# Parts of the weight ternarization moved from VectorE to GpSimd, and a weight's column sums formed by additions on GpSimd

## The chip, the cores and the metric

The kernel runs on one core of one Trainium2 chip. The metric is the time of one execution on the device, in microseconds (us), as the median of several runs. Five engines work side by side, each on its own queue of instructions in order: TensorE (PE in the profile) for matrix products, VectorE (DVE), ScalarE (ACT), GpSimd (POOL) and SyncE (SP), which here only issues transfers. They meet through semaphores: an instruction adds to one when it is done, and another engine waits for a value.

## What is computed

The input x is 2 batches of 2048 tokens with 512 features. A feed-forward block, an attention of rank one and the same feed-forward block again are each added to it. Cut to what matters:

```
def ternarize_weights(w):
    gamma = jnp.mean(jnp.abs(w))
    return jnp.sign(jnp.round(w / (gamma + EPS))) * gamma

def bitlinear(x, w):                       # x and w enter as their quantized values
    xn = layer_norm(x)
    return jnp.einsum('bsd,od->bso', absmax_quant(xn), ternarize_weights(w))

h = gelu(bitlinear(x, w_fc))               # 512 -> 2048
y = bitlinear(h, w_proj)                   # 2048 -> 512

x = x + 0.5 * ffn(layernorm(x))
x = x + attention(layernorm(x))
x = x + 0.5 * ffn(layernorm(x))
```

A ternary weight is -1, 0 or 1: 1 where w is above half its mean magnitude, -1 where it is below minus that. Both weights are 512 by 2048 and arrive as 32-bit numbers. The thresholds need the mean over a whole weight, so nothing can be ternarized before all of it is loaded and summed. The layer norm of h is put behind the second product: its scale is applied to the product, and its mean is subtracted by way of the column sums of the second ternary weight (`Tsum`, one row repeated on all 128 partitions).

## The kernel before

The tokens are handled in tiles of 512 (four groups of 128), 8 tiles per feed-forward pass, so 16 tiles in all. A tile has 16 steps (called blocks `b` or steps `s`): a step is one group of 128 tokens by one quarter (512) of the 2048 hidden columns. Tile 0 runs its steps quarter by quarter: steps 0 to 3 use quarter 0 of the first weight, steps 4 to 7 quarter 1, and so on. So the weights can be made ternary quarter by quarter while the first products run.

One step goes through the engines like this. PE makes the first product into a bank `H` (`fc0`, line 588, 8 matmuls, in tile 0; line 596 in the later tiles, where a Strassen-like scheme with 7 products per 8 replaces it). ACT applies gelu (`gelu`, line 888, into a ring `gf` of three buffers in `scratch`), rounds to a high half in f16 (`high`, line 896) and takes the square sums for the variance (`square`, line 903). DVE makes the low half (`hidden`, line 1144: gelu value times a scale minus the high half, both operands in SBUF). SP turns both halves by a transposing transfer (line 356). PE multiplies them by the second ternary weight (`proj`, line 647, 8 matmuls), five steps later in tile 0 (`LAG` is 6). `gelu(s)` waits until the low half and the square of step s-3 are done, since they read the buffer it overwrites, and `fc0(s)` waits for `gelu(s-2)`.

What is done around this in tile 0:

- DVE sums magnitudes of the first weight with ACT's help; PE adds over partitions (line 803); DVE forms the two thresholds (lines 1534, 1536) and makes quarter 0 ternary in four chunks of 128x512 (`ternary`: a mask by line 1492, f32 to f16, and a comparison minus the mask by line 1494, f32 to fp8). `fc0(0)` uses each chunk as it comes.
- DVE then sums one part of the second weight (`abs_sum_p(2)`, line 1550) and makes quarter 1 ternary in one piece (128x2048). ACT sums parts 0, 1 and, after step 0, part 3 (line 976).
- In step 1 DVE forms the thresholds of the second weight (lines 1566 to 1572, after PE's line 811) and makes its quarter 0 ternary. The other quarters follow in steps 3, 5, 7, 9 and 11; the last three take their mask from ACT (`sign`, line 990; `ternary_signed`, line 1503).
- In step 15, ahead of `fc0(15)`, PE multiplies a matrix of ones by all 16 chunks of the ternary second weight (line 818, 16 matmuls into bank `HG`), and DVE copies the column sums to `Tsum` (line 1581).
- From step 12 on DVE forms the weight blocks that tile 1 needs (`make_blocks`, lines 1397 to 1404), and between them the inputs of tile 1 (`low_F`, line 1124; `row_F`, line 1107; `sum_rows`, lines 1114 to 1119). In tile 1 it seeds bank `HG` (`seed_c12`, line 1132) for a product of PE.
- GpSimd has little to do in tile 0: constants, four casts (line 562), loads of x (line 422, each a transfer of 512 KB), and `rows_F` (lines 436 to 457, a chain of operations on 128x2 values). Behind tile 0 it runs `post(0)` and `post(1)` (lines 479 to 491), which need all sums of gelu and of squares and give the scales by which DVE adds the second product to x (line 1152).

```
            for c in range(DC):
                ternary(0, wf_st[:, c, 0:D], wf_quarter(0)[:, c // 2, c % 2, :], low16[:, 0, :], tern_f)
...
            abs_sum_p(2)
            ternary_f(D, D)
            dve.wait_ge(scal, 5)
```

The order of the work on every engine is written out by hand in the program; nothing is reordered later.

Of the kernel before, what the change touches and what calls it, by code (L numbers as in the profile page):

```python
# [52 lines left out]
def macaron_kernel(nc, x, WT, W, b, wfT, wpT, out):  # L53
# [24 lines left out]
    with ExitStack() as ctx:  # L78
# [82 lines left out]

        low16 = SB[:].rearrange("p j d -> p (j d)").bitcast(F16).rearrange("p (s d) -> p s d", d=D)
# [3 lines left out]

        ut = region(4104, 2048, F16).rearrange("p (r h d) -> p r h d", r=4, h=2)
# [73 lines left out]
        tern_f, tern_p = sem("tern_f"), sem("tern_p")  # L241
        tsum_ready, tsum_saved = sem("tsum_ready"), sem("tsum_saved")

# [160 lines left out]
        def _(pool):  # L404
# [88 lines left out]
            def load_WT(c):  # L493
                if c == 0:
                    pool.wait_ge(tern_f, 7)
                pool.dma_start(WT_st[:, c, :], WT_v[:, c, :]).then_inc(s_WT[c // 2], 16)
# [63 lines left out]
            for i in range(SUB):  # L560
                pool.wait_ge(ln_v["F"], i + 1)
                nc.gpsimd.tensor_copy(hl0[:, 0, i, 0:D], (vb if i < 2 else ub)[:, i % 2, :]).then_inc(ln_hi["F"], 1)
            pool.wait_ge(s_wp[3], 16)
            load_x(2)
            load_x(3)
            rows_F(1)
# [3 lines left out]
            pool.wait_ge(tern_p, 4)  # L570
            nc.gpsimd.memset(hlA[:, 0, :, D:D + 2], 1.0).then_inc(one_set, 1)
# [8 lines left out]
        def _(pe):  # L580
            def fc0(s):
                i, j = sub_quarter(0, s)
                wait(pe, gelu_done, s - 1)
                pe.wait_ge(x0_saved, i + 1)
                for c in range(DC):
                    pe.wait_ge(tern_f, c + 1 if j == 0 else DC + j)
                    for h in range(2):
                        last = nc.tensor.matmul(H[s % 2][:], xT0[:, DC * h + c, i * P:(i + 1) * P],  # L588
                                                wf_quarter(j)[:, c // 2, c % 2, :],
                                                start=(c == 0 and h == 0), stop=(c == DC - 1 and h == 1))  # L590
                last.then_inc(h_ready, 1)
# [43 lines left out]
            def proj(n, s):  # L635
                i, j = sub_quarter(n, s)
                Q = STEPS * n + s
                u = SUB * n + i
                if n == 0:
                    pe.wait_ge(tern_p, j + 1)  # L640
                wait_turned_g(pe, Q)
                first, last_q = (j == 0, j == 3) if n == 0 else (s % 8 in (0, 1), s % 8 in (6, 7))
                if first and n > 0:
                    pe.wait_ge(a_read, u - 3 if u < 6 else u - 1)
                for f in range(4):
                    for h in range(2):
                        last = nc.tensor.matmul(A_of(u)[:], GT[:, Q % T_RING, 4 * h + f, :], wp[:, 4 * j + f, :],  # L647
                                                start=(first and f == 0 and h == 0),
                                                stop=(last_q and f == 3 and h == 1))
                last.then_inc(proj_done, 1)  # L650
# [156 lines left out]
            def first(b):  # L807
                if b == 4:
                    pe.wait_ge(abs_act, 5)
                    pe.wait_ge(abs_dve, 4)  # L810
                    nc.tensor.matmul(A[0][:, 0:4], ones32[:], absum[:, 1, 0:4], start=True, stop=True
                                     ).then_inc(total_ready, 1)
                if b == 6:
                    pe.wait_ge(scal, 6)
                if b == 15:
                    pe.wait_ge(tern_p, 4)
                    for c in range(FB):
                        last = nc.tensor.matmul(HG[:], ones16[:], wp[:, c, :], start=(c == 0),
                                                stop=(c == FB - 1))
                    last.then_inc(tsum_ready, 1)  # L820

            tile(0, False, False, first)
            for n in range(1, 2 * NT):
                tile(n, n <= NT, NT - 1 <= n < 2 * NT - 1, drain=n == 2 * NT - 1)
                if n in (NT - 2, NT + 2):
                    rows(n // NT, n)
# [3 lines left out]
        def _(act):  # L830
# [110 lines left out]
            def tile0(hooks):  # L941
                for s in range(STEPS):
                    gelu(0, s)
                    high(0, s)
                    square(0, s)
                    hooks(s)
                    rows(0, s, False, False, True)

# [30 lines left out]
            def sign(k):  # L979

                if k > 0:
                    act.wait_ge((tern_f, tern_p)[k - 1], (DC + 3, 3)[k - 1])
# [30 lines left out]
            def first(b):  # L1013
                if b == 0:
                    abs_sum_p(3)
# [28 lines left out]
        def _(dve):  # L1044
# [466 lines left out]
            def ternary_p(i):  # L1511
                ternary(1, wp_st[i // 2][:, 4 * (i % 2):4 * (i % 2) + 4, :], wp[:, 4 * i:4 * i + 4, :], low16, tern_p)
# [26 lines left out]
            for c in range(DC):  # L1539
# [12 lines left out]

            abs_sum_p(2)
            ternary_f(D, D)
            dve.wait_ge(scal, 5)

            def first(b):
# [6 lines left out]
                if b == 1:  # L1564
# [9 lines left out]
                if b in (1, 5):  # L1574
                    ternary_p((1, 5).index(b))
# [81 lines left out]
```

## Time and profile before

| | |
|---|---|
| median of 3 runs | 1047.08 us (1046.64 to 1048.05) |
| the profiled execution | 1048.39 us, its span 1046.6 us |
| PE busy | 1021.1 us, 98% |
| DVE, ACT, POOL busy | 791.9, 745.5, 432.5 us |
| chain that ended last | PE 81%, DVE 6%, DMA 4%, POOL 3% |

The span is the part of the execution that the profiler saw, from its first to its last instruction; 1.79 us lie around it. PE is busy in nearly all of the span, so the way to read this profile is by the few stretches where PE waits or where it does work that could be left out. The whole change lies in the first 75 us.

### The profile page before, as it was taken

The page shows a single profiled execution, that of the slowest core. Times are in us where ns is not written, and L with a number is a line of the kernel's source. Part 1 is how long each engine was busy: PE and PEld are TensorE (multiplying, and loading weights), DVE is VectorE, ACT ScalarE, POOL GpSimd, SP SyncE. Part 2 cuts the span into 40 slices and gives each one's busy share as a digit, 9 for nine tenths or more (in the row PEclk, how much of TensorE's full clock was granted, in tenths as well). Part 3 has the DMA queues.
Part 4 walks back from the last instruction along what each step waited for, and adds up shares of the span by engine and source line. Part 5 has one row for each costly group of instructions (what it writes and reads, how often), then busy time and mean ns, then how long its engine had stood idle before and what let it go on. Part 6 is the DMA issues. An engine that isn't in the chain of part 4 may idle for free.

```text
span 1046.6 us, 16829 instructions
## 1 busy us (share of the span) xinstructions
PE 1021.1 (98%) x5178; PEld 483.5 (46%) x5178; DVE 791.9 (76%) x1423; ACT 745.5 (71%) x1633; POOL 432.5 (41%) x1118
## 2 busy tenths in 40 slices
PE   3999999999999999999999999999999999999998
PEld 1444544445454455544544544454444444444443
DVE  7989787887868678888688785788766767766645
ACT  6876787786868656687587685565877767766875
POOL 1537556463627336444173133254422334333310
PEclk9999999999999999999999999999999999999999
DMA  9675868588657757666557587576566767755764
GB/s 361 121 135 114 177 121 166 94 157 164 132 111 140 143 98 150 105 113 117 95 110 123 92 159 113 122 164 129 114 137 124 142 130 131 148 104 111 139 128 111
DMA packets 436777, 139.80 MB, mean 134 GB/s; under 512 B 425936, under 2 KB 425936, under 8 KB 436176
## 3 DMA queue, kind: packets, MB, share of 16 engines
q1 hardware_dynamic: 430560, 123.00, 61.0%
q0 software_dynamic: 4576, 15.73, 6.0%
q8 instruction: 41, 0.67, 0.3%
q14 instruction: 48, 0.39, 0.1%
q10 hardware_dynamic: 1552, 0.01, 0.1%
HBM read 25.17 MB, written 8.39 MB: 32 GB/s over the span
## 4 chain that ended last, share of the span: by engine, by line
PE 81%; DVE 6%; DMA 4%; POOL 3%; issue 3%; ACT 1%; SPq 1%; DVEq 0%; POOLq 0%; ACTq 0%
PE A L647 35%; PE H L596 17%; PE HY L596 8%; PE S L691 7%; PE HG L596 4%; PE S L665 3%; PE H L588 2%; DMA Gacc<-WT 2%; DMA X<-wfT 1%; PE SQ L665 1%; PE SQ L762 1%; DVE scratch L1305 1%; DVE scratch L1144 1%; DVE X L1152 1%; ACT xT L976 1%
## 5 line engine op out<-in xcount | busy, mean ns | idle before, releaser
L647 PE MATMUL A<-wp,scratch 128*128 128x512 fp8e4 x1984 | 468.1, 379 | 0.8 <-DVE X L1152 0.5
L647 PEld LDWEIGHTS A<-wp,scratch 128*128 128x128 f16 x1984 | 193.6, 98 | 236.2 <-issue 2.2
L1144 DVE SCALAR_TENSOR_TENSOR scratch<-scratch,kap 128x512 f16<-128x512 f32 x256 | 191.1, 747 | 102.7 <-ACT scratch L896 101.5
L596 PE MATMUL H<-wf,xT 128*128 128x512 fp8e4 x960 | 227.3, 379 | 2.2 <-DMA xT<-scratch 1.0
L896 ACT ACTIVATE scratch<-scratch,kap 128x512 f16<-128x512 f32 x256 | 184.8, 722 | 8.3
L903 ACT ACTIVATE scratch<-scratch 128x512 fp8e4<-128x512 f32 x256 | 157.5, 615 | 0.0
L596 PEld LDWEIGHTS H<-wf,xT 128*128 128x128 f16 x960 | 92.7, 98 | 111.8 <-DVE HG L1132 3.3
L596 PE MATMUL HY<-wf,xT 128*128 128x512 fp8e4 x480 | 123.2, 379 | 0.0
L479 POOL TENSOR_TENSOR g_half<-g_tot 128x8 f32<-128x8 f32 x31 | 9.1, 295 | 271.3 <-ACT scratch L903 271.3
L888 ACT ACTIVATE scratch<-scratch,hscale 128x512 f32<-128x512 f32 x60 | 43.3, 721 | 107.5 <-DVE scratch L1138 107.4
L888 ACT ACTIVATE scratch<-HY,hscale 128x512 f32<-128x512 f32 x60 | 41.0, 683 | 79.2 <-PE HY L596 79.2
L691 PE MATMUL S<-U,qT 128*128 128x512 f16 x384 | 88.1, 379 | 0.0
L888 ACT ACTIVATE scratch<-H,hscale 128x512 f32<-128x512 f32 x76 | 51.6, 679 | 43.2 <-PE H L596 37.2
L1124 DVE TENSOR_TENSOR scratch<-scratch 128x512 f16<-128x512 f32 (+1 forms) x90 | 69.7, 774 | 8.9 <-ACT scratch L864 8.9
L596 PEld LDWEIGHTS HY<-wf,xT 128*128 128x128 f16 x480 | 46.7, 98 | 54.3
L888 ACT ACTIVATE scratch<-HG,hscale 128x512 f32<-128x512 f32 x60 | 41.0, 684 | 33.6 <-PE HG L596 33.6
L1138 DVE TENSOR_TENSOR scratch<-H,E 128x512 f32<-128x512 f32 x60 | 41.4, 689 | 29.9 <-PE H L596 28.0
L596 PE MATMUL HG<-wf,xT 128*128 128x512 fp8e4 x240 | 61.6, 379 | 0.0
L864 ACT ACTIVATE scratch<-scratch 128x512 f16<-128x512 f32 (+1 forms) x90 | 61.6, 685 | 0.0
L691 PEld LDWEIGHTS S<-U,qT 128*128 128x128 f16 x384 | 37.6, 98 | 45.3 <-issue 0.2
L1152 DVE SCALAR_TENSOR_TENSOR X<-A,cP,X 128x512 f32<-128x512 f32 x60 | 44.8, 746 | 15.2 <-POOL nmc L491 12.3
L443 POOL TENSOR_TENSOR pA<-stA 128x2 f32<-128x2 f32 (+1 forms) x15 | 7.2, 481 | 109.2 <-DVE stA L1050 109.2
(270 smaller groups left out, 1486.1 us busy)
## 6 DMA issues: line engine op xcount, KB each, us to landing
out<-X SPq DMA_DIRECT2D x32, 256.0 KB, 2.5
X<-x POOLq DMA_DIRECT2D x14, 512.0 KB, 5.0
X<-wfT SPq DMA_DIRECT2D x4, 1024.0 KB, 9.7
scratch<-scratch SPq DMA_TRANSPOSE x256, 3.2
qT<-WT POOLq DMA_DIRECT2D x12, 256.0 KB, 3.9
Gacc<-WT POOLq DMA_DIRECT2D x12, 256.0 KB, 3.9
X<-wpT SPq DMA_DIRECT2D x2, 1024.0 KB, 15.8
scratch<-wpT SPq DMA_DIRECT2D x2, 1024.0 KB, 20.1
```

Of the source, the lines that this page charges most:

```text
L596: last = nc.tensor.matmul(dst[:], xT_block(G // 2, rows, h, c), wf[:, G % 2, block, c, :], start=start and c == 0 and h == 0, stop=False, ...
L647: last = nc.tensor.matmul(A_of(u)[:], GT[:, Q % T_RING, 4 * h + f, :], wp[:, 4 * j + f, :], start=(first and f == 0 and h == 0), stop=(las ...
L665: last = nc.tensor.matmul(g[:, a:w], hlA[:, l, s, m * P:(m + 1) * P], hlA[:, r, s, m * P + a:m * P + w], start=(s == 0 and i == 0), stop=( ...
L691: last = nc.tensor.matmul(S0[:], qT[:, DC * l + c, s * P:(s + 1) * P], U[:, 0, r, c, :], start=(c == 0 and i == 0), stop=(c == DC - 1 and ...
L864: nc.scalar.activation(hl_part(i, 0), fv[:, at:at + w], ACT.Copy).then_inc(ln_hi["F"], 1)
L888: nc.scalar.activation(gf[:, Q % G_RING, :], src, ACT.Gelu, scale=hscale[:, 0:1], accum_out=g_sum[:, n % 2, i, j:j + 1]).then_inc(gelu_don ...
L896: nc.scalar.activation(GP[:, Q % P_RING, 0:D], gf[:, Q % G_RING, :], ACT.Copy, scale=kap[:, 0:1]).then_inc(hi_done, 1)
L903: nc.scalar.activation(dump, gf[:, Q % G_RING, :], ACT.Square, saturate=False, accum_out=g_sq[:, n % 2, i, j:j + 1]).then_inc(sq_done, 1)
L1124: V.tensor_tensor(hl_part(i, 1), fv[:, at:at + w], hl_part(i, 0), ALU.subtract).then_inc(ln_lo["F"], 1)
L1138: V.tensor_tensor(gf[:, Q % G_RING, :], H[G % 2][:], E5[:], ALU.add).then_inc(c22_made, 1)
L1144: V.scalar_tensor_tensor(g[:, D:2 * D], gf[:, Q % G_RING, :], kap[:, 0:1], g[:, 0:D], ALU.mult, ALU.subtract).then_inc(lo_done, 1)
L1152: V.scalar_tensor_tensor(X[:, row, :], A_of(SUB * n + i)[:], cP[:, i:i + 1], X[:, row, :], ALU.mult, ALU.add).then_inc(a_read, 1)
```

## The change

GpSimd takes four chunks of 128x512 off DVE: the last chunk of quarter 0 and the last two of quarter 1 of the first weight, and the last chunk of quarter 0 of the second weight. It makes each with three instructions: two masks (`tensor_scalar`, below and above the thresholds, f32 to f16) and their difference (`tensor_tensor`, f16 to fp8). DVE makes the other chunks; those of quarter 1 now come before its sums of magnitudes, of which it takes part 3 over from ACT. The second weight's first ternary piece moves from step 1 to step 0 of DVE. ACT takes the square of a step of tile 0 two steps later. The column sums of the second weight are formed by GpSimd adding its four quarters (128x2048 each, three additions into f16) and PE multiplying ones by the 4 chunks of the result behind tile 0, instead of by all 16 chunks ahead of `fc0(15)`.

```
+        tsum16 = Gacc[:, 0:2, :].rearrange("p c d -> p (c d)").bitcast(F16).rearrange("p (c d) -> p c d", d=D)
+        low_g, high_g = region(7176, 256, F16), region(7432, 256, F16)
@@ GpSimd
+            def ternary_g(k, j, src, dst):
+
+                if k > 0:
+                    pool.wait_ge(tern_g, k)
+                ts(low_g, src, theta[:, j, 1:2], None, ALU.is_lt).then_inc(mask_g, 1)
+                ts(high_g, src, theta[:, j, 0:1], None, ALU.is_gt).then_inc(mask_g, 1)
+                pool.wait_ge(mask_g, 2 * k + 2)
+                tt(dst, high_g, low_g, ALU.subtract, saturate=False).then_inc(tern_g, 1)
+
+            pool.wait_ge(thr_f, 2)
+            ternary_g(0, 0, wf_st[:, DC - 1, 0:D], wf_quarter(0)[:, 1, 1, :])
+            for c in range(2):
+                ternary_g(1 + c, 0, wf_st[:, 2 + c, D:2 * D], wf_quarter(1)[:, 1, c, :])
             pool.wait_ge(s_wp[3], 16)
             load_x(2)
             load_x(3)
+            pool.wait_ge(thr_p, 3)
+            ternary_g(3, 1, wp_st[0][:, 3, :], wp[:, 3, :])
+            pool.wait_ge(tern_g, 4)
             rows_F(1)
             rows_F(2)
             pool.wait_ge(tern_p, 2)
             load_x(4)
             pool.wait_ge(tern_p, 4)
+            pool.wait_ge(tern_g, 4)
+            for j in range(1, 4):
+                if j > 1:
+                    pool.wait_ge(tsum_added, j - 1)
+                tt(tsum16, tsum16 if j > 1 else wp[:, 0:4, :], wp[:, 4 * j:4 * j + 4, :], ALU.add, saturate=False
+                   ).then_inc(tsum_added, 1)
@@ TensorE
-                if b == 15:
-                    pe.wait_ge(tern_p, 4)
-                    for c in range(FB):
-                        last = nc.tensor.matmul(HG[:], ones16[:], wp[:, c, :], start=(c == 0),
-                                                stop=(c == FB - 1))
-                    last.then_inc(tsum_ready, 1)
             tile(0, False, False, first)
+            pe.wait_ge(tsum_added, 3)
+            for c in range(4):
+                last = nc.tensor.matmul(HG[:], ones16[:], tsum16[:, c, :], start=(c == 0), stop=(c == 3))
+            last.then_inc(tsum_ready, 1)
@@ ScalarE
                     gelu(0, s)
                     high(0, s)
-                    square(0, s)
+                    if s >= 2:
+                        square(0, s - 2)
...
+                square(0, STEPS - 2)
+                square(0, STEPS - 1)
...
             def first(b):
-                if b == 0:
-                    abs_sum_p(3)
@@ VectorE
-            for c in range(DC):
+            for c in range(DC - 1):
                 ternary(0, wf_st[:, c, 0:D], wf_quarter(0)[:, c // 2, c % 2, :], low16[:, 0, :], tern_f)
...
+            ternary(0, wf_st[:, 0:2, D:2 * D], wf_quarter(1)[:, 0], low16[:, 0:2, :], tern_f)
             abs_sum_p(2)
-            ternary_f(D, D)
+            abs_sum_p(3)
             dve.wait_ge(scal, 5)
...
-                if b in (1, 5):
-                    ternary_p((1, 5).index(b))
+                if b in (0, 5):
+                    ternary_p((0, 5).index(b))
```

`ternary_p(0)` covers three chunks instead of four, and the waits of PE and ACT are set to the new counts.

GpSimd's queue at the start, before the change (row 562 is the last cast, 422 the loads of x, 443 the first operation of `rows_F`):

```order
L562 CAST scratch<-scratch 128x512 [waits ln_vF] x4
L422 DMA X<-x 128x1024 [waits wp_loaded3]
L422 DMA X<-x 128x1024
L443 TENSOR_TENSOR pF<-st 128x2 [waits ln_statF]
L444 TENSOR_TENSOR pF<-pF 128x2 [waits pool_step]
```

and with the change:

```order
L566 CAST scratch<-scratch 128x512 [waits ln_vF] x4
L572 TENSOR_SCALAR scratch<-X,theta 128x512 [waits thr_f]
L573 TENSOR_SCALAR scratch<-X,theta 128x512
L575 TENSOR_TENSOR wf<-scratch 128x512 [waits masks_by_gpsimd]
...
L426 DMA X<-x 128x1024 [waits wp_loaded3]
L426 DMA X<-x 128x1024
L572 TENSOR_SCALAR scratch<-X,theta 128x512 [waits tern_by_gpsimd,thr_p]
L573 TENSOR_SCALAR scratch<-X,theta 128x512
L575 TENSOR_TENSOR wp<-scratch 128x512 [waits masks_by_gpsimd]
```

The three instructions stand there three times ahead of the loads of x and once behind them; the additions of 128x2048 (line 596 of the changed program) come at the end of tile 0, ahead of `post(0)`.

DVE's queue from the thresholds of the first weight to the first ternary piece of the second, before the change:

```order
L1494 SCALAR_TENSOR_TENSOR wf<-X,theta,SB 128x512 [waits mask_ready]
...
L1550 TENSOR_REDUCE absum<-scratch 128x1 [waits wp_loaded2]
L1492 TENSOR_SCALAR SB<-X,theta 128x2048 [waits tern_f]
L1494 SCALAR_TENSOR_TENSOR wf<-X,theta,SB 128x2x1024 [waits mask_ready]
L1144 SCALAR_TENSOR_TENSOR scratch<-scratch,kap 128x512 [waits hi_done,scalars_chain]
L1144 SCALAR_TENSOR_TENSOR scratch<-scratch,kap 128x512 [waits hi_done]
L1566 TENSOR_REDUCE gam<-A 128x1 [waits total_ready]
...
L1492 TENSOR_SCALAR SB<-X,theta 128x2048 [waits tern_f,thr_p]
L1494 SCALAR_TENSOR_TENSOR wp<-X,theta,SB 128x2048 [waits mask_ready]
```

and with the change:

```order
L1525 SCALAR_TENSOR_TENSOR wf<-X,theta,SB 128x512 [waits mask_ready]
...
L1523 TENSOR_SCALAR SB<-X,theta 128x1024 [waits tern_f]
L1525 SCALAR_TENSOR_TENSOR wf<-X,theta,SB 128x1024 [waits mask_ready]
L1583 TENSOR_REDUCE absum<-scratch 128x1 [waits wp_loaded2]
L1583 TENSOR_REDUCE absum<-scratch 128x1 [waits wp_loaded3]
L1175 SCALAR_TENSOR_TENSOR scratch<-scratch,kap 128x512 [waits hi_done,scalars_chain]
L1600 TENSOR_REDUCE gam<-A 128x1 [waits total_ready]
...
L1523 TENSOR_SCALAR SB<-X,theta 128x1536 [waits tern_f,thr_p]
L1525 SCALAR_TENSOR_TENSOR wp<-X,theta,SB 128x1536 [waits mask_ready]
```

DVE has one pair of 128x512 less, half of the 128x2048 pair, a quarter of the last pair, and one reduction more; one low half (L1144) now comes behind the last pair.

## Rows read from the trace of the kernel before

**Rows 1.** The page, busy time of each engine over the span.

```profile
PE 1021.1 (98%) x5178; PEld 483.5 (46%) x5178; DVE 791.9 (76%) x1423; ACT 745.5 (71%) x1633; POOL 432.5 (41%) x1118
```

**Rows 2.** Waits of PE, 0 to 100 us: us in total, times, longest.

```profile
PE H L588 <- DVE wf L1494: 1.7, 4, 0.9
PE H L596 <- DVE HG L1132: 0.6, 1, 0.6
```

**Rows 3.** Chain that ended last, in order of time: start, us, what.

```profile
33.31 2.36 DVE wp L1494
35.72 1.90 PE A L647 x8
...
68.70 3.45 PE HG L818 x16
```

**Rows 4.** Timeline of DVE, 18 to 36 us: start, us, what.

```profile
18.28 0.48 DVE L1492 TENSOR_SCALAR SB<-X,theta 128x512 f16<-128x512 f32 x1
18.80 0.75 DVE L1494 SCALAR_TENSOR_TENSOR wf<-X,theta,SB 128x512 fp8e4<-128x512 f32 x1
...
23.98 2.29 DVE L1550 TENSOR_REDUCE absum<-scratch 128x1 f32<-128x2048 f32 x1
26.18 1.28 DVE L1492 TENSOR_SCALAR SB<-X,theta 128x2048 f16<-128x2048 f32 x1
29.77 1.41 DVE L1144 SCALAR_TENSOR_TENSOR scratch<-scratch,kap 128x512 f16<-128x512 f32 x2
31.48 0.16 DVE L1566 TENSOR_REDUCE gam<-A 128x1 f32<-128x4 f32 x1 [0.31 <-PE A L811]
...
31.99 1.28 DVE L1492 TENSOR_SCALAR SB<-X,theta 128x2048 f16<-128x2048 f32 x1
```

**Rows 5.** GpSimd's groups by form: line, shapes, count, busy us, mean ns of one.

```profile
L551 POOL TENSOR_SCALAR muT<-scratch 128x128 f16<-128x128 f16 x8 | 4.0, 532 | 0.1
L562 POOL CAST scratch<-scratch 128x512 f16<-128x512 f32 x4 | 2.4, 611 | 1.7 <-ACT scratch L836 1.5
```

**Rows 6.** Timeline of GpSimd and DVE at 39, 43, 376 and 658 us.

```profile
39.41 2.35 DVE L1494 SCALAR_TENSOR_TENSOR wf<-X,theta,SB 128x2048 fp8e4<-128x2048 f32 x1
39.52 2.32 POOL L445 TENSOR_SCALAR pF<-pF 128x2 f32<-128x2 f32 x1
43.41 0.19 POOL L450 TENSOR_SCALAR pF<-pF 128x2 f32<-128x2 f32 x1
375.73 0.53 POOL L551 TENSOR_SCALAR muT<-scratch 128x128 f16<-128x128 f16 x1
375.86 0.68 DVE L1107 TENSOR_SCALAR scratch<-X,rf,nbF 128x512 f32<-128x512 f32 x1
657.64 1.00 DVE L1107 TENSOR_SCALAR scratch<-X,rf,nbF 128x512 f32<-128x512 f32 x2
```

**Rows 7.** Busy time by stretch: PE, PEld, DVE, ACT, POOL, PE clock, DMA share, GB/s.

```profile
64.96:84.26 19.30, 19.28 (x90) 8.50 (x88) 19.09 (x27) 10.36 (x25) 6.90 (x19) 1.00 0.63 106
64.96:75.40 10.44, 10.44 (x50) 4.68 (x49) 10.37 (x12) 5.79 (x16) 0.14 (x2) 1.00 0.85 154
```

**Rows 8.** Timeline of GpSimd, DVE and PE: the loads of x, and 64 to 85 us.

```profile
26.91 1.33 POOL L422 DMA_DIRECT2D X<-x  x2 [13.58 <-DMA scratch<-wpT]
...
64.89 0.68 DVE L1124 TENSOR_TENSOR scratch<-scratch 128x512 f16<-128x512 f32 x1
...
76.15 0.68 DVE L1581 COPY Tsum<-HG 128x512 f32<-128x512 f32 x1
76.22 0.19 POOL L479 TENSOR_TENSOR g_half<-g_tot 128x8 f32<-128x8 f32 x1 [11.04 <-ACT scratch L903]
83.57 0.68 DVE L1132 TENSOR_TENSOR HG<-H,E 128x512 f32<-128x512 f32 x1
84.31 1.90 PE L596 MATMUL H<-wf,xT 128*128 128x512 fp8e4 x8
```

**Rows 9.** The page's DMA issues: the turning of the step's halves, us to landing.

```profile
scratch<-scratch SPq DMA_TRANSPOSE x256, 3.2
```

More of the change, by code:

```diff
@@ L241, in macaron_kernel @@
         tern_f, tern_p = sem("tern_f"), sem("tern_p")
+        tern_g, mask_g = sem("tern_by_gpsimd"), sem("masks_by_gpsimd")
         tsum_ready, tsum_saved = sem("tsum_ready"), sem("tsum_saved")
+        tsum_added = sem("tsum_added")
         u_chain, u_scale, u_hi, u_lo = (sem(n) for n in ("u_chain", "u_scale", "u_hi", "u_lo"))
@@ L494, in load_WT @@
                 if c == 0:
-                    pool.wait_ge(tern_f, 7)
+                    pool.wait_ge(tern_f, 6)
                 pool.dma_start(WT_st[:, c, :], WT_v[:, c, :]).then_inc(s_WT[c // 2], 16)
@@ L585, in fc0 @@
                 for c in range(DC):
-                    pe.wait_ge(tern_f, c + 1 if j == 0 else DC + j)
+                    if j < 2 and c >= (DC - 1, 2)[j]:
+                        pe.wait_ge(tern_g, c - DC + 2 if j == 0 else c)
+                    else:
+                        pe.wait_ge(tern_f, c + 1 if j == 0 else DC - 1 + j)
                     for h in range(2):
@@ L640, in proj @@
                     pe.wait_ge(tern_p, j + 1)
+                    if j == 0:
+                        pe.wait_ge(tern_g, 4)
                 wait_turned_g(pe, Q)
@@ L808, in first @@
                 if b == 4:
-                    pe.wait_ge(abs_act, 5)
-                    pe.wait_ge(abs_dve, 4)
+                    pe.wait_ge(abs_act, 4)
+                    pe.wait_ge(abs_dve, 5)
                     nc.tensor.matmul(A[0][:, 0:4], ones32[:], absum[:, 1, 0:4], start=True, stop=True
@@ L981, in sign @@
                 if k > 0:
-                    act.wait_ge((tern_f, tern_p)[k - 1], (DC + 3, 3)[k - 1])
+                    act.wait_ge((tern_f, tern_p)[k - 1], (DC + 2, 3)[k - 1])
                 else:
@@ L1511, in ternary_p @@
             def ternary_p(i):
-                ternary(1, wp_st[i // 2][:, 4 * (i % 2):4 * (i % 2) + 4, :], wp[:, 4 * i:4 * i + 4, :], low16, tern_p)
+                w = 3 if i == 0 else 4
+                ternary(1, wp_st[i // 2][:, 4 * (i % 2):4 * (i % 2) + w, :], wp[:, 4 * i:4 * i + w, :], low16[:, 0:w, :],
+                        tern_p)
             def abs_sum(c, a, w, k):
@@ L1563, in first @@
                                    sign16.rearrange("p (h c) d -> p h c d", h=2), tern_f)
-                if b == 1:
+                if b == 0:
                     dve.wait_ge(total_ready, 2)
```

## The prediction

> **What bounds the kernel now.** I first read the busy times: PE is busy for 98% of the span [rows 1], so a change can win only where PE waits or does work that can be left out, and it loses wherever it makes PE wait anew. Then the waits of PE in the first 100 us [rows 2], behind the loading, which is not touched: small ones for DVE's ternary chunks (1.7 us in four) and one of 0.6 us for DVE's seed of bank HG. The chain [rows 3] shows where the start ends: DVE's ternary piece of the second weight ends at 35.67, PE's first second-product starts at 35.72, and from there PE hardly pauses. So the front is set by DVE until 35.7 us. The chain also holds the 16 matmuls of the column sums, 3.45 us. The timeline of DVE [rows 4] gives the pieces of the front.
>
> The last view is DVE's busy time between 64.96 us, where the last ternary piece is done, and 84.26 us: 19.09 of 19.30 us [rows 7]. DVE runs without a real pause until its seed at 83.57, which PE awaits: it starts the product behind it at 84.31 [rows 8], 0.6 us late [rows 2]. So in this second stretch DVE, not PE, is the one that must not be held up. What delays DVE there delays PE by as much.
>
> **What one GpSimd instruction costs.** No row shows a comparison or an addition of this size. A small one takes 0.19 us [rows 6], a cast of 512 elements from f32 to f16 0.611, and a multiplication of 128 elements 0.532 [rows 5]. The cast gives (0.611 - 0.19)/510 = 0.83 ns per element beyond the fixed part, the multiplication (0.53 - 0.19)/126 = 2.7 ns. A mask of 512 elements lies between 0.61 us (it is f32 to f16, like the cast) and 0.19 + 1.38 = 1.57 us (it has arithmetic, like the multiplication). I take the middle, 1.1 us, as each row shares one trait. The additions and subtractions read two tensors. At the cast's rate for each stream that is 1.66 ns per element: 1.04 us for 512 and 0.19 + 3.4 = 3.6 us for 2048. I take these, since the cast is the row with the larger tensor; the ends for 2048 elements are 1.9 us (one stream) and 5.7 us (the multiplication's rate), for 512 they are 0.61 and 1.57.
>
> The Trainium skill has a measured price for one of them: GPSIMD Engine Reference, section 3.1, gives 4497 ns for an addition of 2048 elements in f32. No run here shows it; by it the sum below would be 2.7 us more.
>
> **Who stops whom.** At 39.52 GpSimd's small operation takes 2.32 us instead of 0.19, and it ends just behind DVE's comparison of 39.41 that takes 2.35 [rows 6]. So GpSimd stands still while DVE runs an instruction with two operands in SBUF, and gets in between it and the next one. The other direction shows once: DVE's operation at 375.86 takes 0.68 us instead of 0.50, beside GpSimd's multiplication of 375.73 to 376.26 [rows 6]. I take it that whichever started first holds the other up until its end. GpSimd's operations before were too short for this to matter; the new ones are longer than DVE's own.
>
> The Trainium skill says the same of this direction, as a rule against the change: SBUF — State Buffer, section "Who interferes with whom", has the two engines share a pair of ports as an exclusive lock, held for a whole instruction, for DVE instructions with two SBUF inputs or in a two-port mode. One row agrees with its 0.18 us; a rival below stands for its being wrong.
>
> **The front.** Without GpSimd the new path of DVE from 18.28 us is: three chunk pairs of 0.48 + 0.75 [rows 4], 3.7; the pair of 128x1024, 0.75 + 1.28 between the prices of 512 [rows 4] and 2048 (1.28 and 2.35 [rows 4, 6]), 2.0; two reductions of 2.2 from start to start (23.98 to 26.18 [rows 4]), 4.4 (part 3, which ACT did, is the second); one low half, 0.7; from the total at 31.48 to the mask at 31.99 0.5; the pair of 128x1536, 1.0 + 1.8; gaps 0.3. It ends at 32.8. The first low half, ready at about 29.9 in that case, needs 3.2 us for its turning [rows 9], so PE could start at 33.1: 2.6 us earlier than now. ACT is not in the way, as it has 1.9 us of sums less and its first squares later.
>
> With GpSimd the two alternate. The masks and comparisons of DVE are all of the kinds that exclude GpSimd, so behind each DVE instruction one of GpSimd's gets in. Behind D1 (mask) to D7 (mask of the wide pair) come seven of the nine instructions of the first three pieces, five masks and two subtractions. The other two run beside the reductions, which read one tensor and exclude nothing in these rows. Behind the last pair's two instructions come two masks, and the last subtraction must be done before PE starts. That is 7 masks and 3 subtractions on the path: 7 x 1.1 + 3 x 1.04 = 10.8 us. PE's start comes to 32.8 + 10.8 = 43.6 instead of 35.7: **+7.9 us** for the front. The ends are 10 x 0.61 = 6.1, so +3.2, and 10 x 1.57 = 15.7, so +12.8. The loads of x start behind the ninth instruction, about 34 us instead of 26.9 [rows 8]; their first reader is two low halves behind the last pair, so this costs nothing, the cover being the second weight's thresholds and pair. Moving one low half behind that pair costs nothing either: its turned result is needed two PE pieces (3.5 us) after the first.
>
> **The column sums.** PE has 12 matmuls of 128x512 less, 12/16 of 3.45, so 2.6 us. But they lie in the stretch in which DVE is the limit, and PE would only wait longer for the seed at 84.3. I count nothing. The three additions start when the last ternary piece is done. Each waits for at most one DVE instruction and then holds DVE for its length; DVE's work of that stretch has two SBUF operands nearly throughout. So DVE's run to the seed gets longer by the additions: 3 x 3.6 = **+10.8 us**. The ends are 5.7 and 17.1. PE waits for the sums behind tile 0, then for the weight blocks, then for the seed: all three within the same 10.8. Behind the seed nothing gives it back, since PE has almost no pause there.
>
> The squares two steps later put `post(0)` at most two squares (1.4 us) later. It then starts behind the additions, at about 64.96 + 0.6 + 10.8 + DVE's two in between, 2.0 = 78.4 in the old time against 76.22 [rows 8]: 2.2 later, less than the 10.8 by which all its readers move. It costs nothing; if the additions were free, this chain would be the next that is late.
>
> **Sum.** 7.9 + 10.8 = 18.7 us on the profiled execution's 1048.39 us gives 1067.1. The median of the runs is 1.3 us under that execution, so I forecast **1065.8 us**. The ends of both terms give +8.9 and +29.9, so 1056 to 1077.
>
> **Rivals.**
>
> *Rival 1: GpSimd does not hold DVE up.* For it: the one row in that direction is a stretch of 0.18 us. Against it: that row. Then GpSimd's own queue counts. Nine instructions from 18.3 take 6 x 1.1 + 3 x 1.04 = 9.7, the last piece 3.2 from the thresholds at about 30.4 (the path above less the last pair's 2.8), so PE starts at 33.6 (-2.1); the additions end 10.8 us behind the last piece, and four matmuls (0.9) later DVE can copy, at 11.7, where it copies 11.2 behind it now (76.15 [rows 8]): +0.5. Together -1.6, 1045.5 us. With the dear prices the front is +2.8 (9 x 1.57, the loads' issue of 1.33 [rows 8] and 3 x 1.57 from 18.3, so 38.5) and the additions end 17.1 behind the last piece, +6.8: together +9.6, 1056.7.
>
> *Rival 2, faster: GpSimd's work hides wholly.* DVE is not stopped and GpSimd is as fast as its cast [rows 5]. PE starts at 33.1, -2.6, and the additions (5.7) are done when tile 0 ends, 10.44 - 3.45 = 7.0 us behind the last piece [rows 3, 7]. The 2.6 of PE's matmuls are lost at the seed. That is 1044.5 us. It decides at additions of 3.7 us each without a stop of DVE.
>
> *Rival 3: DVE is stopped, but the front's gaps swallow much of it and prices are at their low end.* Then +3.2 and +5.7 less what PE can catch up at the seed, about 1 us: 1055.
>
> *Rival 4: nothing to be measured*, within 0.2% (2.1 us, about what a measurement of this kernel can tell): Rival 1 with middle prices, 1045.5, or its losses and gains even.
>
> **Chances.** The forecast with its ends 0.58; rival 3 and the part of rival 1 that loses 0.22; the even case 0.09; faster by over 0.2% 0.11. So slower 0.80, same 0.09, faster 0.11. The range leaves out the faster cases and the dearest tenth: 1048 to 1076.
>
> **What would show it.** In the changed profile the masks at GpSimd should take 1.1 us (0.6 to 1.6), the additions 3.6 (1.9 to 5.7) and longer where a DVE instruction is ahead. DVE's comparisons of 128x512 should read well over 0.75 us in the front, and its operations behind the last ternary piece should show three of 4 us or more. PE's first second-product should start near 43.6 us, and a wait of PE for GpSimd's sums should stand behind tile 0. It is wrong if DVE's comparisons keep 0.75 us beside GpSimd's masks (then rival 1 or 2), or if DVE shows pauses between the last piece and the seed, so that it was not the limit there.

## The result, and the profile after

The changed kernel takes 1063.87 us (median of 6 runs, 1062.72 to 1065.43) beside 1048.37 us for the kernel before on the same chip: a ratio of 1.0147, with a 95% interval of 1.0129 to 1.0165, or 15.5 us more. The forecast was 1065.8 (1048 to 1076), slower; its two terms were 7.9 us for the front and 10.8 for the column sums.

The page of the changed kernel, busy time by engine:

```profile
PE 1023.3 (96%) x5166; PEld 482.5 (45%) x5166; DVE 804.2 (76%) x1422; ACT 744.5 (70%) x1631; POOL 470.3 (44%) x1133
```

GpSimd has 37.8 us more than in [rows 1], VectorE 12.3 more although it has one instruction less: its instructions got longer. PE has 12 matmuls less and 2.2 us more, which is a first sign of matmuls at a lower granted clock.

The waits of PE from 0 to 120 us (us in total, times, longest; the one for the loading is left out):

```profile
...
PE H L626 <- DMA xT<-scratch: 4.0, 1, 4.0
PE A L679 <- issue: 3.8, 1, 3.8
PE HG L851 <- POOL Gacc L596: 3.4, 1, 3.4
PE H L618 <- DVE wf L1525: 2.9, 3, 1.2
PE H L618 <- POOL wf L575: 1.3, 1, 1.3
```

Against [rows 2] there are four new ones. The 3.4 us are the wait for GpSimd's sums behind tile 0; the 4.0 behind it are for tile 1's input, which VectorE made late. The other two belong to the front, where GpSimd's third and fourth pieces are awaited (the second of them is the line with "issue": the next row shows that it ends with GpSimd's last subtraction).

The timeline of the front, VectorE and GpSimd beside each other:

```profile
18.21 0.49 DVE L1523 TENSOR_SCALAR SB<-X,theta 128x512 f16<-128x512 f32 x1
18.28 1.87 POOL L572 TENSOR_SCALAR scratch<-X,theta 128x512 f16<-128x512 f32 x1 [5.21 <-DVE theta L1569]
18.73 1.06 DVE L1525 SCALAR_TENSOR_TENSOR wf<-X,theta,SB 128x512 fp8e4<-128x512 f32 x1
19.83 0.60 DVE L1523 TENSOR_SCALAR SB<-X,theta 128x512 f16<-128x512 f32 x1
...
21.94 1.20 POOL L575 TENSOR_TENSOR wf<-scratch 128x512 fp8e4<-128x512 f16 x1
22.18 1.51 DVE L1525 SCALAR_TENSOR_TENSOR wf<-X,theta,SB 128x512 fp8e4<-128x512 f32 x1
...
28.87 1.57 POOL L572 TENSOR_SCALAR scratch<-X,theta 128x512 f16<-128x512 f32 x1
...
33.42 2.59 DVE L1525 SCALAR_TENSOR_TENSOR wp<-X,theta,SB 128x1536 fp8e4<-128x1536 f32 x1
34.34 1.36 POOL L426 DMA_DIRECT2D X<-x  x2
...
39.29 1.16 POOL L575 TENSOR_TENSOR wp<-scratch 128x512 fp8e4<-128x512 f16 x1
...
40.55 3.20 PE L679 MATMUL A<-wp,scratch 128*128 128x512 fp8e4 x8 [3.76 <-issue]
```

A mask takes GpSimd 1.57 us beside a reduction, at 28.87, the dear end of my two. But a comparison of VectorE beside a mask takes 1.06 us instead of 0.75 [rows 4], and a mask of its own 0.60 instead of 0.48: the stops are 0.3 and 0.1 us, not the mask's length. Beside a subtraction it takes 1.51, a stop of 0.8. VectorE's part of the front ends at 33.42 + 2.59 = 36.0, much as before (35.67 [rows 3]). It is GpSimd's own queue that is late: its fourth piece ends at 40.45 and PE starts at 40.55, against 35.72 [rows 3].

PE had then been idle for 3.76 us, and its eight matmuls take 3.20 us against 1.90 [rows 3]. Busy time by stretch (PE, PEld, DVE, ACT, POOL, PE clock, DMA share, GB/s):

```profile
36.00:40.50 4.50, 0.79 (x4) 0.17 (x2) 3.59 (x6) 2.89 (x7) 4.36 (x3) 1.00 1.03 294
40.50:45.69 5.19, 5.14 (x17) 1.98 (x18) 5.16 (x5) 1.34 (x3) 4.75 (x6) 0.67 0.47 90
68.72:97.96 29.24, 21.86 (x88) 8.83 (x86) 29.03 (x25) 11.17 (x28) 27.18 (x28) 0.82 0.38 64
88.00:94.00 6.00, 6.00 (x19) 2.24 (x20) 5.83 (x11) 2.23 (x4) 5.23 (x11) 0.65 0.52 99
```

The granted clock was 0.67 on average from 40.50 to 45.69: behind the idle time PE ran a while at its lower level of 1.2 GHz, and again around 88 us, behind the waits of 3.4 and 4.0 us. In the kernel before it was 1.00 from 36.0 to 45.7 us and in both stretches of [rows 7]. The third line is VectorE's run from the last ternary piece to the seed of HG. The same stretch of the kernel before, up to the seed:

```profile
64.96:83.57 18.61, 18.61 (x88) 8.40 (x87) 18.40 (x25) 9.67 (x24) 6.37 (x16) 1.00 0.63 103
```

VectorE is busy for 29.03 of 29.24 us against 18.40 of 18.61, each time with 25 instructions. The row of before says one thing more: PE too was busy for all of the 18.61 us.

That run, in the timeline:

```profile
68.81 4.19 POOL L596 TENSOR_TENSOR Gacc<-wp 128x2048 f16<-128x2048 fp8e4 x1 [5.74 <-DVE wp L1534]
69.25 4.31 DVE L1175 SCALAR_TENSOR_TENSOR scratch<-scratch,kap 128x512 f16<-128x512 f32 x1
...
73.09 8.93 POOL L596 TENSOR_TENSOR Gacc<-Gacc,wp 128x2048 f16<-128x2048 f16 x2
73.48 4.85 DVE L1428 TENSOR_TENSOR wf<-wf 128x1024 fp8e4<-128x1024 fp8e4 x1
...
78.36 4.74 DVE L1430 TENSOR_TENSOR wf<-wf 128x1024 fp8e4<-128x1024 fp8e4 x1
...
82.06 1.10 POOL L483 TENSOR_TENSOR g_half<-g_tot 128x8 f32<-128x8 f32 x1
82.07 1.89 PE L851 MATMUL HG<-Gacc,ones 128*128 128x512 f16 x4 [3.42 <-POOL Gacc L596]
...
97.96 0.68 DVE L1163 TENSOR_TENSOR HG<-H,E 128x512 f32<-128x512 f32 x1
98.70 1.90 PE L626 MATMUL H<-wf,xT 128*128 128x512 fp8e4 x8
```

The reader is to see three instructions of VectorE of 4.3 to 4.9 us where 0.75, 1.22 and 1.23 are usual, one per addition: they lie across GpSimd's additions (4.19, 4.16 and 4.69 us, ending at 73.00, 77.26 and 82.02) and end 0.6 to 1.1 us behind them. The stops are 3.56, 3.63 and 3.51, so 10.7 us. The seed starts at 97.96 against 83.57 [rows 8], 14.4 later: 3.8 of it were there when the last piece ended (68.72 against 64.96), and 10.6 came in the run.

### The profile page after: what moved, and what is told of

Its sections match the earlier page's. It is cut to its first block, busy times and chain, and to the rows that moved or that the text cites. A ratio compares the mean times of both kernels' runs of the same rounds, so it can differ in the third digit from the quotient of the medians.

```text
span 1061.7 us, 16819 instructions
## 1 busy us (share of the span) xinstructions
PE 1023.3 (96%) x5166; PEld 482.5 (45%) x5166; DVE 804.2 (76%) x1422; ACT 744.5 (70%) x1631; POOL 470.3 (44%) x1133
## 4 chain that ended last, share of the span: by engine, by line
PE 81%; DVE 7%; DMA 4%; POOL 3%; issue 3%; ACT 1%; SPq 1%; DVEq 0%; POOLq 0%; ACTq 0%
PE A L679 35%; PE H L626 17%; PE HY L626 9%; PE S L723 7%; PE HG L626 4%; PE S L697 3%; DMA Gacc<-WT 2%; DVE scratch L1175 1%; PE SQ L697 1%; DMA qT<-WT 1%; PE H L618 1%; DVE scratch L1336 1%; PE SQ L794 1%; DMA xT<-scratch 1%; POOL scratch L573 1%
## 5 line engine op out<-in xcount | busy, mean ns | idle before, releaser
L1175 DVE SCALAR_TENSOR_TENSOR scratch<-scratch,kap 128x512 f16<-128x512 f32 x256 | 195.5, 764 | 103.6 <-ACT scratch L926 102.3
L1183 DVE SCALAR_TENSOR_TENSOR X<-A,cP,X 128x512 f32<-128x512 f32 x60 | 44.7, 746 | 16.0 <-POOL nmc L495 13.1
```

Source lines behind the costliest of these rows:

```text
L1175: V.scalar_tensor_tensor(g[:, D:2 * D], gf[:, Q % G_RING, :], kap[:, 0:1], g[:, 0:D], ALU.mult, ALU.subtract).then_inc(lo_done, 1)
L1183: V.scalar_tensor_tensor(X[:, row, :], A_of(SUB * n + i)[:], cP[:, i:i + 1], X[:, row, :], ALU.mult, ALU.add).then_inc(a_read, 1)
```

## The experiments

Eleven kernels were run besides the changed one. The difference in us is worked out from the ratio and the kernel before of that session (about 1048); so are its bounds in brackets.

### The change without the additions

```
-            pe.wait_ge(tsum_added, 3)
-            for c in range(4):
-                last = nc.tensor.matmul(HG[:], ones16[:], tsum16[:, c, :], ...
+                if b == 15:
+                    pe.wait_ge(tern_p, 4)
+                    for c in range(FB):
+                        last = nc.tensor.matmul(HG[:], ones16[:], wp[:, c, :], ...
```

and no additions on GpSimd.

> The change without its additions: GpSimd makes the four chunks, squares are late, and TensorE sums all 16 chunks ahead of fc0(15) as before. Theory (the additions stop VectorE's run from the last ternary piece to the seed of bank HG, and that run sets the end; the front moves that run by only 3.8 us): VectorE's run is as long as before, 18.6 us, the last ternary piece ends near 68.7 us, and the total is 3.5 to 5 us above the kernel before, 10 to 11 us under the change. Rival (TensorE's own delay in the front, 6.5 us with its half-speed matmuls, is what counts): 6 to 7 us above the kernel before.

Measured: ratio 1.0097 (1.0069 to 1.0125), 10.2 us above the kernel before (7.2 to 13.1; 10.0 by the medians alone, the figure in a later expectation). Both expectations were too low. Its timeline, VectorE and GpSimd around the end of tile 0:

```profile
83.84 0.75 DVE L1172 SCALAR_TENSOR_TENSOR scratch<-scratch,kap 128x512 f16<-128x512 f32 x1 [2.75 <-ACT scratch L923]
...
86.08 0.21 POOL L483 TENSOR_TENSOR g_half<-g_tot 128x8 f32<-128x8 f32 x1 [15.29 <-ACT scratch L930]
91.93 0.68 DVE L1160 TENSOR_TENSOR HG<-H,E 128x512 f32<-128x512 f32 x1
```

Without the additions VectorE is no longer the one that is late: it waits 2.75 us for ScalarE, which waits for PE. PE is late by the front and by its matmuls at the lower clock, and unlike in the change it has all 16 matmuls of the sums ahead of the last gelu. `post(0)` starts 9.9 us later than in [rows 8], and PE waits 2.3 us for the second seed, which comes behind `post(0)` on VectorE. So there are three chains side by side, and my theory had followed only one.

The profiled execution is the slowest of its run, 3.9 us above the median. With the same front as the change its granted clock was 0.67 from 24 to 32 us already (1.00 in the change), and PE's second product of the second weight starts at 47.54 instead of 45.69. So some 1.9 of the 9.9 us belong to this execution.

### The additions alone

The kernel before with the three additions, the wait and the four matmuls behind tile 0, as in the change's diff, and nothing else of it.

> The kernel before with the column sums by three additions on GpSimd and four matmuls behind tile 0, and nothing else of the change. Theory: the additions take 4.2 to 4.5 us each and stop VectorE for 3.5 to 3.6 each, so the time rises by 10.5 to 11.5 us. Rival (the loss is TensorE's wait for the sums behind tile 0, 13.3 us of additions against 7.0 us of remaining work, less 2.6 us of matmuls): a rise of 3.7 us, up to 6 with matmuls at half speed behind the wait.

Measured: ratio 1.0090 (1.0063 to 1.0116), 9.4 us more (6.6 to 12.2). The rival's 3.7 to 6 lies outside, the theory's 10.5 to 11.5 inside. Its seed starts at 94.26, 10.7 us later than before, and the three long instructions are there again (4.32, 4.85, 4.73 us). The two halves of the change cost 10.2 and 9.4 apart and 15.5 together, as if VectorE's delay covered a part of PE's. The 4.1 us between them are no more than the intervals allow, so the traces speak for this and the times alone don't show it.

### Two additions that nobody uses

```
+            for j in range(1, 3):
+                if j > 1:
+                    pool.wait_ge(tsum_added, j - 1)
+                tt(tsum16, tsum16 if j > 1 else wp[:, 0:4, :], wp[:, 4 * j:4 * j + 4, :], ALU.add, saturate=False
+                   ).then_inc(tsum_added, 1)
+            pool.wait_ge(tsum_added, 2)
```

in the kernel before, behind the wait for the last ternary piece.

> The kernel before, and GpSimd adds quarters of the second ternary weight twice (128x2048 each) behind the last ternary piece; nobody uses the result, and TensorE sums as before. So no wait for sums is left, only the presence of the additions. Theory: VectorE is stopped for 3.5 us by each, the seed comes 7 us later, the time rises by 6.5 to 7.5 us. Rival (waits for the result are what costs): a rise under 1 us, as post(0) starts no later than before (2 x 4.4 = 8.8 us behind the last piece against 11.3).

Measured: ratio 1.0066 (1.0045 to 1.0087), 6.9 us more, where 6.5 to 7.5 was expected. Nothing waits for these results. `post(0)`, which stands behind them in GpSimd's queue, starts at 76.51 against 76.22 [rows 8], and VectorE doesn't wait for its means. So the cost is the additions' presence beside VectorE alone:

```profile
65.35 4.19 POOL L576 TENSOR_TENSOR Gacc<-wp 128x2048 f16<-128x2048 fp8e4 x1 [5.35 <-DVE wp L1511]
65.78 4.32 DVE L1152 SCALAR_TENSOR_TENSOR scratch<-scratch,kap 128x512 f16<-128x512 f32 x1
69.62 4.16 POOL L576 TENSOR_TENSOR Gacc<-Gacc,wp 128x2048 f16<-128x2048 f16 x1
70.02 4.85 DVE L1405 TENSOR_TENSOR wf<-wf 128x1024 fp8e4<-128x1024 fp8e4 x1
```

VectorE's instruction ends at 70.10, 0.56 us behind the addition's end at 69.54, as if it had started its work only then. This is the run that shows the mechanism of the column sums: stops of 3.57 and 3.63 us here, so 7.2 for two additions beside 6.9 in the time, and 10.7 for three in the change.

### Two scalings that nobody uses

The same with `ts(tsum16, low16, 0.5, None, ALU.mult)` in place of each addition: one input, 2048 elements in f16.

> As the run with two unused additions, but GpSimd multiplies a tensor of 128x2048 in f16 by a constant, twice (its result is not used either). From the masks (1.57 us for 512) each should take about 5.6 us, longer than an addition. Theory (an addition keeps VectorE out to its end, but a one-input operation only for 0.1 to 0.4 us in 1.6, as the comparisons beside the masks show): VectorE's instructions are lengthened by 2 us at most in all, and the time rises by 0 to 2 us. Rival (every long GpSimd operation holds VectorE for its whole length): two times 5.6 us, a rise of 9 to 11 us.

Measured: ratio 1.0066 (1.0042 to 1.0089), 6.9 us more. Neither theory held. From its timelines:

```profile
65.00 5.76 POOL L576 TENSOR_SCALAR Gacc<-SB 128x2048 f16<-128x2048 f16 x1 [5.35 <-DVE wp L1510]
65.42 4.14 DVE L1151 SCALAR_TENSOR_TENSOR scratch<-scratch,kap 128x512 f16<-128x512 f32 x1
...
70.85 6.34 POOL L576 TENSOR_SCALAR Gacc<-SB 128x2048 f16<-128x2048 f16 x1
71.88 4.39 DVE L1131 TENSOR_TENSOR scratch<-scratch 128x768 f16<-128x768 f32 x1
```

VectorE is stopped 3.39 us by the first (4.14 instead of 0.75) and 3.44 by the second (4.39 instead of 0.95), so by as much as an addition does. But it goes on 1.2 us before the first scaling ends, and 0.9 before the second. (The end of the first in the profile is not far off: the second, which waits for its signal, starts at 70.85.) So a scaling of 5.8 to 6.3 us does not keep VectorE out to its end, while an addition of 4.2 does. One reading is that GpSimd keeps VectorE out as long as it still reads its input; a scaling would have read all of it well before it has written the last result. The trace does not show reads, so this stays a reading. A longest stop of about 3.5 us would fit this run and the last as well, but not the masks of the front, which stopped VectorE for 0.3 us of their 1.7 to 1.9.

### The new order without GpSimd's chunks

The change without `ternary_g` and without the additions: VectorE makes all chunks, quarter 1 ahead of its two reductions, the first piece of the second weight in step 0; the squares are late.

> The change without any work for GpSimd: VectorE makes all chunks, quarter 1 ahead of its two reductions (part 3 is still VectorE's), the second weight's first piece in step 0, squares two steps late, TensorE sums all 16 chunks. Theory (GpSimd's chunks are the front's cost): VectorE's path to the first second-product is 18.3 + 4 x 1.3 + 3.7 + 4.4 + 0.7 + 0.5 + 3.7 = 36.5 us against 35.7, so 0.5 to 2 us above the kernel before. Rival (the new order itself, with a reduction more for VectorE and late squares, is the cost): 6 us or more above it, as in the run with GpSimd's chunks and TensorE's sums.

Measured: ratio 1.0040 (1.0024 to 1.0056), 4.2 us more (2.5 to 5.9): above the theory's 2, below the rival's 6. PE's waits name two things, the first new one in the front and the second at the second seed:

```profile
PE H L601 <- DVE HG L1138: 2.3, 1, 2.3
PE A L816 <- DVE absum L1558: 1.7, 1, 1.7
```

The reduction that VectorE took over from ScalarE makes PE's sum over partitions wait 1.7 us. The 2.3 us at the seed led to the next run, in which late squares alone cost 2.7 us. From here to the run with all four chunks it is 6.0 us, which is what GpSimd's chunks cost.

### Late squares alone

```
                     high(0, s)
-                    square(0, s)
+                    if s >= 2:
+                        square(0, s - 2)
...
+                square(0, STEPS - 2)
+                square(0, STEPS - 1)
```

in the kernel before.

> The kernel before with the squares of tile 0 two steps later, nothing else. Theory (the late squares free ScalarE for the second gelu, so that the second weight's thresholds come up to 0.6 us earlier, and post(0), 1.4 us later, is not awaited): 0 to 0.7 us faster, within the noise of the measurement. Rival (post(0) is on the chain that ended last, so its delay costs): 0.8 to 1.4 us slower.

Measured: ratio 1.0026 (1.0012 to 1.0041), 2.7 us more (1.3 to 4.3). The rival was right. Its timeline:

```profile
77.83 0.20 POOL L479 TENSOR_TENSOR g_half<-g_tot 128x8 f32<-128x8 f32 x1 [12.54 <-ACT scratch L903]
91.72 0.75 DVE L1155 SCALAR_TENSOR_TENSOR X<-S,cP,X 128x512 f32<-128x512 f32 x1 [2.48 <-POOL nmc L491]
...
99.06 0.69 DVE L1135 TENSOR_TENSOR HG<-H,E 128x512 f32<-128x512 f32 x1
99.82 1.04 PE L596 MATMUL H<-wf,xT 128*128 128x512 fp8e4 x4 [2.27 <-DVE HG L1135]
```

`post(0)` starts at 77.83 instead of 76.22 [rows 8], VectorE waits 2.48 us for the means it makes, and the seed behind this in its queue lets PE wait 2.27 us.

### One chunk alone

The kernel before, with only the last chunk of quarter 0 of the first weight made by GpSimd (its three instructions, ahead of the loads of x).

> The kernel before, and GpSimd makes only the last chunk of quarter 0 of the first weight; everything else as before. Theory (three GpSimd instructions stop VectorE by about 0.3 to 0.8 us each, 1.5 in all, and save it a pair of 1.3): VectorE's front is as long as before or up to 0.5 us longer, TensorE gets the fourth chunk near 23.3 us against 23.5, and the time is the same within 1 us. Rival (handing a chunk over gains its 1.3 us): 1 us faster or more.

Measured: ratio 1.0012 (0.9997 to 1.0027), 1.3 us more (-0.3 to 2.8). No gain of 1 us: handing over a pair of 1.3 us is worth nothing, since the stops give it back. In its trace VectorE starts the reduction behind quarter 0 at 24.05 against 23.98 [rows 4]; that PE's first second-product starts at 36.86, 1.1 us later than before, was not followed up.

### Three chunks instead of four

The run with GpSimd's chunks and TensorE's sums, with the fourth piece given back to VectorE (`w = 4`).

> As the run with GpSimd's chunks and TensorE's sums, but VectorE makes the second weight's quarter 0 whole, so that GpSimd has three chunks, all ahead of the loads of x. Theory (GpSimd's own length counts in the front: its fourth piece, behind nine instructions and two load issues, ended near 40.5 us while VectorE's part ended at 36.0, and TensorE then ran at half speed after its idle time): the first second-product starts near 37 us, little of the time at half speed is left, and the total is 4.5 to 7 us above the kernel before, against 10.0 with four chunks. Rival (what counts are VectorE's stops by GpSimd's first nine instructions): 9 to 10 us above it.

Measured: ratio 1.0047 (1.0035 to 1.0059), 4.9 us more, inside the theory's 4.5 to 7.

```profile
33.75 3.12 DVE L1517 SCALAR_TENSOR_TENSOR wp<-X,theta,SB 128x2048 fp8e4<-128x2048 f32 x1
36.94 1.89 PE L669 MATMUL A<-wp,scratch 128*128 128x512 fp8e4 x8
```

PE starts at 36.94, right behind VectorE, and at full speed (1.89 us for eight). Three chunks cost 0.7 us over none (4.9 against 4.2), which is within the noise, the fourth 5.3 (10.2 against 4.9), which is not. So the dear part of the front is the piece that stands in GpSimd's queue behind nine slow instructions and two load issues, and which PE awaits.

### The change with the squares undone

> The whole change, but each square of tile 0 in its own step as before. Late squares alone cost 2.7 us. Theory (the additions delay VectorE's run by more than post(0) is late, so the late squares are covered): within 1 us of the change, 14.5 to 16.5 us above the kernel before. Rival (the costs add): 12 to 13.5 us above it.

Measured: ratio 1.0146 (1.0131 to 1.0161), 15.3 us above the kernel before, as the change itself. Beside the additions the late squares cost nothing: `post(0)` starts at 82.20 in this run and at 82.06 in the change, behind the additions either way.

### Two that looked for a gain

ScalarE instead of VectorE copies the column sums to `Tsum`, first with late squares:

```
-                if b == 15:
-                    dve.wait_ge(tsum_ready, 1)
-                    V.tensor_copy(Tsum[:], HG[:]).then_inc(tsum_saved, 1)
...
             tile0(first)
+            act.wait_ge(tsum_ready, 1)
+            nc.scalar.activation(Tsum[:], HG[:], ACT.Copy).then_inc(tsum_saved, 1)
```

> Late squares, and ScalarE instead of VectorE copies the column sums out of their bank behind tile 0, where ScalarE is idle. Theory (VectorE's run between the last ternary piece and the seed sets the end, with TensorE 0.6 us ahead of it): the run is 0.7 us shorter, TensorE waits 0.6 us less, and the time falls by 0.5 to 1.3 us against the kernel before. Rival (TensorE alone sets the end): no difference.

Measured: ratio 1.0015 (1.0001 to 1.0029), 1.6 us more. The theory left out what the late squares cost by themselves, 2.7 us, as measured in the same session. Against that run it is 1.1 us better, within the noise of both. Then the copy with squares as before, and PE's 16 matmuls moved behind tile 0:

> The kernel before with TensorE's 16 matmuls for the sums moved behind tile 0 and ScalarE copying the result. Theory (at the seeds of 83.6 and 97.3 us three chains arrive within 0.6 us of each other: TensorE's own work, VectorE's run, and post(0) with its readers): the last gelu of tile 0 comes 3.4 us earlier and with it post(0), VectorE's run is 0.7 us shorter, TensorE loses its two waits of 0.6 us: 0.7 to 1.3 us faster than before. Rival (one of the three is not relieved by this): within 0.5 us of before.

Measured: ratio 0.9994 (0.9985 to 1.0003), 0.6 us faster, with an interval that holds no change. In its trace both seeds come earlier (83.14 and 96.60 instead of 83.57 and 97.25) and PE's wait is gone, as expected, but the gain is too small to be shown.

## Why the prediction was right, and where not

The time fell inside the range, 1.9 us from the forecast, and the direction was right. As a difference the forecast was 3.2 us off (18.7 against 15.5), since the kernel before was 1.3 us slower this time. The range was wide, and rival 3 (1055) and the dear end of rival 1 (1056.7) lay in it too, so the time alone does not pick among them; the traces do. By its steps:

**What bounds the kernel.** That VectorE's run up to the seed must not be held up was right, and it is the step that carried the forecast. The unused additions show it: nobody waits for them, and they cost 6.9 us. That PE is not the limit there was a misreading. The 0.6 us of [rows 2] belong to the second seed, not to the first:

```profile
97.25 0.69 DVE L1132 TENSOR_TENSOR HG<-H,E 128x512 f32<-128x512 f32 x1
...
98.00 1.90 PE L596 MATMUL H<-wf,xT 128*128 128x512 fp8e4 x8 [0.56 <-DVE HG L1132]
```

At the first seed PE was busy until 84.24 and went on at 84.31. So both engines were at their limit, and a delay of either one costs. And "PE would only wait longer for the seed" hid a third chain, `post(0)` with its readers.

**The column sums, +10.8.** The run to the seed grew by 10.6 us. The term was right in size for a partly wrong reason. I priced an addition at 3.6 us and took the price as the stop; it takes 4.16 to 4.69 us, and a stop is 3.5 to 3.6, as the stopped instruction starts 0.4 to 1.0 us behind the addition. The Trainium skill's 4.5 us (GPSIMD Engine Reference, section 3.1) was nearer for the length; taken as the stop, it would have made this term 13.5 us, 2.9 too much. That the matmuls saved are worth nothing here fits too, as PE then waited 3.4 us for the sums and 4.0 for its input.

**The front, +7.9.** Mis-sized, and its mechanism wrong. I let every GpSimd instruction stop VectorE for its length, ten of them, 10.8 us. The comparisons and masks of VectorE between 18 and 36 us were longer by about 2.4 us in all: three comparisons 1.4, three masks 0.2, the wide last comparison 0.8. The path without stops, 32.8 by my sum, lacked the 0.7 us that VectorE waits for PE's total at 31.86. VectorE's part ended at 36.0 instead of 43.6. What delayed PE was what rival 1 had: GpSimd's own queue with masks at 1.57 us or more. With such prices rival 1 gave 38.5; it was 40.5, as VectorE stops GpSimd too, up to 2.31 us for a mask. The run with three chunks shows that this is the cost, as it vanishes with the fourth piece. That moving one low half behind the last pair costs nothing can't be seen in the change, where PE is late anyway; in the run with the new order alone PE waits 0.4 us for its turned result, and in the one with three chunks 1.3.

**What I had not in the sum.** Behind 3.76 us of idle time PE ran at its lower clock level: eight matmuls 3.20 us instead of 1.90, the next eight 2.30 instead of 1.89. With that it is 6.5 us late by its second product (45.69 against 39.19 us). And I had not seen that ScalarE had slack. The same mask before and after:

```profile
51.47 2.00 ACT L990 ACTIVATE muT<-scratch,theta 128x2048 f16<-128x2048 f32 x1 [3.04 <-DVE wf L1503]
54.84 1.99 ACT L1023 ACTIVATE muT<-scratch,theta 128x2048 f16<-128x2048 f32 x1
```

Before, ScalarE waited 3.04 us for VectorE there; in the change it doesn't wait. So of PE's 6.5 us only 3.8 reach VectorE's last ternary piece. For the front, then: 7.9 forecast, 3.1 less as PE starts at 40.55 and not at 43.6, 1.7 more by the clock, 2.7 less by the slack, which leaves 3.8. At the seed it is 3.8 + 10.6 = 14.4, against 18.7 forecast and 15.5 measured at the end. That the forecast landed near is in part luck: the front's stops, 10.8 us by my sum, were 2.4, and GpSimd's own queue, which was not in the sum, cost much of the rest. What the last 1.1 us are was not followed up.

**The squares.** "It costs nothing" held in the change, and "this chain would be the next that is late" held as well: alone they cost 2.7 us, more than the 1.4 by which I had them late. Under the additions they are covered: undoing them changed nothing that could be measured.

**The locking rule.** The row of 0.18 us and the Trainium skill (SBUF — State Buffer, "Who interferes with whom") said the same, and for the additions they hold: VectorE is out until the end. For GpSimd's one-input instructions the measurements differ from "the whole instruction": 3.4 of 5.8 to 6.3 us for a scaling, 0.3 for a mask of 1.7 to 1.9. Here the measurements decide.

## What to carry to other kernels

An elementwise instruction on GpSimd is not free because GpSimd is idle: look at what VectorE does at the same time, and if VectorE's run is on the path, count what it is stopped. Before handing over a piece, place it in the receiving queue with everything in front of it; of four chunks here, the last one cost 5.3 us, the other three together nothing that could be measured. And where several chains meet within a microsecond, don't add costs or gains one by one: late squares cost 2.7 us alone and nothing beside the additions, the halves 10.2 and 9.4 us and the whole 15.5, and taking away PE's 0.6 us at a seed gave nothing that could be measured. An engine that is never idle in a stretch is a limit there, even if another one is as busy.

## What the runs showed of the hardware that was not expected

A one-input `tensor_scalar` is slower on GpSimd than a two-input addition: 5.76 and 6.34 us for 2048 elements in f16 against 4.16 to 4.69 us. Whatever its kind, an instruction of 2048 elements stopped a VectorE instruction with two operands in SBUF for 3.4 to 3.6 us. A mask of 512 elements from f32 (1.7 to 1.9 us) stopped it for 0.3 us only, a subtraction of 512 from f16 (1.2 to 1.8 us) for 0.8.
